# A six-layer local-attention kernel: sine product in one instruction, probabilities scaled in pairs, other step orders

### What is the reference?

```python
def attn_layer(x, Wqkv, qs, ksc, Wo):            # 16 heads of 64, windows of 32 tokens
    q, k, v = heads(x @ Wqkv)                    # [512, 128] @ [128, 3072]
    q = l2norm(q) * qs
    k = l2norm(k) * ksc
    q = q * cos * scale + rotate_half(q) * sin * scale
    k = k * cos / scale + rotate_half(k) * sin / scale
    sim = (q @ [k of the window before, k of this window].T) * 8, masked
    return (softmax(sim) @ v) @ Wo
def ffn_layer(x, g, bln, W1, b1, W2, b2):        # 128 -> 2 x 341 -> 128
    xn = (x - mu) / sqrt(var + 1e-05) * g + bln
    a, gate = split(xn @ W1 + b1)
    return a * gelu(gate) @ W2 + b2
for i in range(6):
    x = attn_layer(shift_tokens(x), ...) + x
    x = ffn_layer(shift_tokens(x), ...) + x
```

### Which lines change?

- The rotary sine part of a step, two VectorE products of 256 elements with the halves swapped, becomes one of 512 with the halves read in reverse order.
- Probabilities are scaled by GpSimd once for each pair of steps, in even steps, and the reciprocal of the sums is taken by VectorE once for each pair, in odd steps; the exponents get four places instead of two.
- The last step of the layer norm, times -0.5 plus the bias, goes from VectorE to ScalarE.
- The order of the pieces within a step is changed on VectorE, ScalarE and TensorE around the feed-forward's parts; `hidden(t2, 1)` moves one step later on VectorE.
- The last feed-forward is cut at 256 tokens instead of 384; some of its parts and two of the three tails move into the last steps of the turns.

```diff
--- before.py
+++ after.py
@@ -165,9 +165,9 @@
...
         neg_max = sb("neg_max", [P, 2, 4])
-        row_sum = sb("row_sum", [P, 2, 4])
-        inv_sum = sb("inv_sum", [P, 2, 4])
-        exps = sb("exps", [P, 2, 4, KT])
+        row_sum = sb("row_sum", [P, SLOTS, 4])
+        inv_sum = sb("inv_sum", [P, DUO, 2 * 4])
+        exps = q_buf[:, 3 * PAIRS * P:4 * PAIRS * P].rearrange("p (a j k) -> p a j k", a=SLOTS, j=4)
         probs = sb("probs", [P, 4, 4, KT])
@@ -303,13 +303,17 @@
...
-        LAST = ((0, 3 * P), (3 * P, TOKENS))
+        LAST = ((0, 2 * P), (2 * P, TOKENS))
         last_in, last_std = sin_part[:, 0, :], sin_part[:, 1, :]
...
             return ps[:, p, 0:LAST[p][1] - LAST[p][0]]
+
+        def tail_bank(b):
+
+            return PS_FF if b == BATCHES - 2 else PS_QKT
@@ -556,12 +560,13 @@
...
                 if in_body(nominal, u, s, WEIGH):
-                    G, g = K - WEIGH, (s - WEIGH) % SLOTS
-                    pool.wait_ge(inv_sum_ready, G + 1)
-                    after(pool, pT_ready, (G - 4) // DUO + 1)
-                    pool.tensor_tensor(probs[:, g, :, :], exps[:, g % 2, :, :],
-                                       inv_sum[:, g % 2, :].rearrange("p (j k) -> p j k", k=1)
-                                       .to_broadcast([P, 4, KT]), ALU.mult).then_inc(probs_ready, 1)
+                    pair, g = (K - WEIGH) // DUO, (s - WEIGH) % SLOTS - 1
+                    pool.wait_ge(inv_sum_ready, pair + 1)
+                    after(pool, pT_ready, pair - 1)
+                    pool.tensor_tensor(probs[:, g:g + DUO, :, :].rearrange("p a j k -> p (a j) k"),
+                                       exps[:, g:g + DUO, :, :].rearrange("p a j k -> p (a j) k"),
+                                       inv_sum[:, g // DUO, :].rearrange("p (j k) -> p j k", k=1)
+                                       .to_broadcast([P, 2 * 4, KT]), ALU.mult).then_inc(probs_ready, 1)
@@ -608,7 +613,6 @@
...
-                normed_probs(it, nominal, u, s, K)
                 if s == 1:
@@ -762,11 +766,11 @@
...
                     act.wait_ge(neg_max_ready, G + 1)
-                    after(act, probs_ready, G - 1)
+                    after(act, probs_ready, G // DUO - 1)
                     for j in range(4):
-                        last = act.activation(exps[:, s % 2, j, :], ps[:, scores_bank(s), j * KT:(j + 1) * KT], ACT.Exp,
+                        last = act.activation(exps[:, s, j, :], ps[:, scores_bank(s), j * KT:(j + 1) * KT], ACT.Exp,
                                               bias=neg_max[:, s % 2, j:j + 1],
-                                              accum_out=row_sum[:, s % 2, j:j + 1])
+                                              accum_out=row_sum[:, s, j:j + 1])
                     last.then_inc(exp_ready, 1)
@@ -810,15 +814,24 @@
...
+            def normed_input(t):
+
+                act.wait_ge(scaled_ready, t + 1)
+                act.activation(ff_in[:, :], ps[:, PS_FF, :], ACT.Identity, bias=ln_b_sb[:, 0:1], scale=-0.5
+                               ).then_inc(ff_norm_ready, 1)
+
             def even_slot(it, nominal, u, s, K, t1, t2):
+                if (nominal, u, s) != (TURNS, 2, 2):
+                    turned_probs(it, nominal, u, s, K)
+                if t2 is not None and (u, s) == (0, 0):
+                    normed_input(t2)
+                if (u, s) == (2, 2) and nominal < TURNS - BATCHES:
+                    split_next(1, it)
                 if t2 is not None and (u, s) == (1, 0):
...
                     next_tokens(it, nominal, u, s)
-                turned_probs(it, nominal, u, s, K)
-                if (u, s) == (2, 2) and nominal < TURNS - BATCHES:
-                    split_next(1, it)
                 if (u, s) == (2, 0) and nominal < TURNS - BATCHES:
@@ -827,11 +840,15 @@
...
                 square_chunk(it, nominal, u, s, K)
+                if (nominal, u, s) == (TURNS, 2, 2):
+                    last_square(0)
...
                 exponents(it, nominal, u, s, K)
+                if (nominal, u, s) == (TURNS, 2, 1):
+                    turned_probs(it, nominal, 2, 2, K + 1)
                 outputs_out(it, nominal, u, s)
@@ -867,9 +884,8 @@
...
             turns(act, slot)
-            last_square(0)
+            last_seed(0)
             last_square(1)
-            last_seed(0)
             last_seed(1)
@@ -1003,7 +1019,8 @@
...
                     dve.wait_ge(exp_ready, K - SCORE + 1)
-                    dve.reciprocal(inv_sum[:, s % 2, :], row_sum[:, s % 2, :]).then_inc(inv_sum_ready, 1)
+                    dve.reciprocal(inv_sum[:, s // DUO, :], row_sum[:, s - 1:s + 1, :].rearrange("p a j -> p (a j)")
+                                   ).then_inc(inv_sum_ready, 1)
@@ -1018,11 +1035,9 @@
...
                     dve.wait_ge(tables_ready, ct + 1)
-                    for h in range(2):
-                        part = rot_table(ct, 1 if cs < 2 else 3, cu)[:, :, h * HALF:(h + 1) * HALF]
-                        last = dve.tensor_tensor(swapped[:, :, h, :], halves[:, :, 1 - h, :],
-                                                 part.to_broadcast([P, 8, HALF]), ALU.mult)
-                    last.then_inc(sin_ready, 1)
+                    dve.tensor_tensor(swapped, halves[:, :, ::-1, :],
+                                      rot_table(ct, 1 if cs < 2 else 3, cu).rearrange("p o (x d) -> p o x d", x=2)
+                                      .to_broadcast([P, 8, 2, HALF]), ALU.mult).then_inc(sin_ready, 1)
@@ -1095,11 +1110,6 @@
...
-            def normed_input(t):
-
-                dve.wait_ge(scaled_ready, t + 1)
-                dve.tensor_scalar(ff_in[:, :], ff, -0.5, ln_b_sb[:, 0:1], ALU.mult, ALU.add).then_inc(ff_norm_ready, 1)
-
             def block_output(t):
@@ -1109,30 +1119,31 @@
...
                 largest(it, nominal, u, s, K)
-                if t2 is not None and (u, s) == (0, 0):
-                    normed_input(t2)
                 sine_products(it, nominal, u, s, K)
...
                     hidden(t2, 0)
+                cosine_product(it, nominal, u, s, K)
+                norm_floor(it, nominal, u, s, K)
+                rotary_sum(it, nominal, u, s, K)
                 if t2 is not None and (u, s) == (0, 0):
                     gate(t2, 0)
-                if t2 is not None and (u, s) == (1, 0):
-                    hidden(t2, 1)
-                cosine_product(it, nominal, u, s, K)
-                inverse_sums(it, nominal, u, s, K)
-                norm_floor(it, nominal, u, s, K)
-                rotary_sum(it, nominal, u, s, K)
+                if t1 is not None and (u, s) == (3, 0):
+                    block_input(t1)
                 if t1 is not None and (u, s) == (3, 2):
                     inverse_std(t1, 0)
-                if t1 is not None and (u, s) == (3, 0):
-                    block_input(t1)
                 if t2 is not None and (u, s) == (2, 0) and nominal < TURNS:
                     block_output(t2)
+                if (nominal, u, s) == (TURNS, 1, 2):
+                    tail(0)
+                if (nominal, u, s) == (TURNS, 2, 0):
+                    last_input(0)
...
                 largest(it, nominal, u, s, K)
+                if t2 is not None and (u, s) == (1, 1):
+                    hidden(t2, 1)
                 sine_products(it, nominal, u, s, K)
@@ -1141,17 +1152,20 @@
...
                     gate(t2, 2)
-                cosine_product(it, nominal, u, s, K)
                 if t1 is not None and (u, s) == (3, 1):
...
                     hidden(t2, 2)
+                cosine_product(it, nominal, u, s, K)
                 if t1 is not None and (u, s) == (3, 3):
...
                 rotary_sum(it, nominal, u, s, K)
+                if (nominal, u, s) == (TURNS, 2, 1):
+                    tail(1)
+                    last_centre(0)
@@ -1181,7 +1195,7 @@
...
                 dve.wait_ge(tail_pe, b + 1)
-                dve.scalar_tensor_tensor(tiles[b], ps[:, 5 + b, :].rearrange("p (t c) -> p t c", c=DIM),
+                dve.scalar_tensor_tensor(tiles[b], ps[:, tail_bank(b), :].rearrange("p (t c) -> p t c", c=DIM),
                                          tanh_gates[:, 1:2], tiles[b], ALU.mult, ALU.add).then_inc(tail_dve, 1)
@@ -1251,25 +1265,22 @@
...
             turns(dve, slot)
-            last_input(0)
             last_input(1)
-            last_centre(0)
             last_centre(1)
-            tail(0)
             last_normed(0)
-            tail(1)
-            last_gate(0, 0)
             last_normed(1)
-            last_gate(0, 1)
-            last_gate(0, 2)
+            for j in range(len(HID_PARTS)):
+                last_gate(0, j)
             block_output(TURNS - 2)
...
                 last_gate(1, j)
-            tail(2)
-            for p in range(len(LAST)):
-                for j in range(len(HID_PARTS)):
-                    last_hidden(p, j)
-                last_output(p)
+            for j in range(len(HID_PARTS)):
+                last_hidden(0, j)
```

(55 more changed lines are left out.)

### What does the profiler show before the change?

How to read it: one execution, slowest core, us unless ns; L and a number is a source line. 1 busy time by engine, 2 the same in 40 slices (tenths; PEclk the granted TensorE clock), 3 DMA queues, 4 the chain that set the end, 5 groups by cost and what they waited for, 6 DMA issues and landing times.

```text
span 1758.8 us, 78319 instructions
## 1 busy us (share of the span) xinstructions
PE 1616.6 (92%) x30202; PEld 1140.1 (65%) x30202; DVE 1459.0 (83%) x3464; ACT 1359.4 (77%) x4742; POOL 1327.1 (75%) x1263
## 2 busy tenths in 40 slices
PE   5689999999999999899999999999999999989987
PEld 4566666666666666666666666666666666667664
DVE  8788887887988888878879788888798798888864
ACT  3387877877878878778788688787797887887872
POOL 2499878787788788787887787887878877868750
PEclk9799999999999999999999999999999999999999
DMA  4122222222222222222222222222222222222221
GB/s 117 26 70 56 64 62 53 60 75 63 58 64 60 53 69 68 64 53 59 63 53 73 66 63 52 57 63 72 66 57 63 54 50 68 56 57 56 51 47 34
DMA packets 205153, 106.19 MB, mean 60 GB/s; under 512 B 33910, under 2 KB 202356, under 8 KB 204788
## 3 DMA queue, kind: packets, MB, share of 16 engines
q1 hardware_dynamic: 202676, 100.14, 23.5%
q10 hardware_dynamic: 2112, 1.05, 0.2%
HBM read 18.38 MB, written 1.05 MB: 11 GB/s over the span
## 4 chain that ended last, share of the span: by engine, by line
PE 52%; DVE 14%; issue 13%; ACT 11%; POOL 6%; SPq 4%; DMA 1%; DVEq 0%; ACTq 0%; POOLq 0%
PE ps L1521 15%; PE ps L1533 7%; PE ps L1409 6%; PE ps L1458 6%; PE ps L1378 5%; PE ps L1573 3%; ACT exps L767 3%; POOL inv_norm L571 3%; PE ps L1445 3%; PE ps L1552 2%; DVE sin_part L1023 2%; POOL rotated L580 2%; PE ps L1369 2%; ACT L741 2%; ACT L740 2%
## 5 line engine op out<-in xcount | busy, mean ns | idle before, releaser
L571 POOL TENSOR_TENSOR inv_norm<-norm_floored,minus_half 128x16 f32<-128x16 f32 x192 | 557.1, 2902 | 274.9 <-DVE norm_floored L1041 267.1
L767 ACT ACTIVATE exps<-ps,neg_max 128x64 f32<-128x64 f32 x1536 | 465.5, 323 | 112.2 <-DVE neg_max L1000 105.3
L580 POOL TENSOR_TENSOR rotated<-rotated,inv_norm 128x512 f32<-128x512 f32 x384 | 401.1, 1045 | 0.1
L767 ACT ACTIVATION_READ_ACCUMULATOR exps<-ps,neg_max 128x1 f32 x1536 | 328.0, 214 | 0.0
L1521 PE MATMUL ps<-wqkv_high,shifted_low 128*128 128x512 f32 x576 | 309.2, 537 | 19.1 <-DVE rotated L1061 17.4
L1023 DVE TENSOR_TENSOR sin_part<-ps,rot 128x256 f32<-128x256 f32 x768 | 286.6, 415 | 5.7 <-ACT squares L799 5.0
L562 POOL TENSOR_TENSOR probs<-exps,inv_sum 128x256 f32<-128x256 f32 x384 | 236.0, 615 | 72.6 <-DVE inv_sum L1006 72.6
L1458 PEld LDWEIGHTS ps<-const,rotated 128*128 128x128 f32 x1536 | 191.0, 141 | 137.8 <-issue 90.8
L799 ACT ACTIVATE squares<-ps 128x512 f32<-128x512 f32 x384 | 239.2, 623 | 38.6 <-PE ps L1521 29.9
L1052 DVE TENSOR_TENSOR ps<-ps,rot 128x512 f32<-128x512 f32 x384 | 264.3, 688 | 0.0
L1061 DVE TENSOR_TENSOR rotated<-ps,sin_part 128x512 f32<-128x512 f32 x384 | 260.8, 679 | 0.4 <-issue 0.3
(11 more groups left out here) (180 smaller groups left out, 2753.1 us busy)
## 6 DMA issues: line engine op xcount, KB each, us to landing
v_moved<-v_tokens SPq DMA_DIRECT2D x768, 64.0 KB, 2.1
v_moved<-v_tokens SPq DMA_DIRECT2D x764, 32.0 KB, 1.9
wqkv_raw<-in_L_ffn_Wqkv_dram SPq DMA_DIRECT2D x48, 192.0 KB, 2.6
wo_sb<-in_L_ffn_Wo_dram SPq DMA_DIRECT2D x6, 512.0 KB
shifted<-stream SPq DMA_DIRECT2D x24, 128.0 KB, 2.3
shifted<-stream SPq DMA_DIRECT2D x24, 127.8 KB, 2.4
w_sb<-in_L_ffn_W_dram SPq DMA_DIRECT2D x6, 341.0 KB
x_tok<-in_x_dram ACTq DMA_DIRECT2D x4, 256.0 KB, 5.2
```

The lines of the kernel that those rows point to most:

```text
L571: pool.tensor_tensor(inv_norm[:, n, :], norm2_floored[:, n, :], minus_half[:, :], ALU.pow).then_inc(inv_norm_ready, 1)
L580: pool.tensor_tensor(rotated[:, cs, :].rearrange("p (h d) -> p h d", h=8), rotated[:, cs, :].rearrange("p (h d) -> p h d", h=8), inv_norm[ ...
L767: last = act.activation(exps[:, s % 2, j, :], ps[:, scores_bank(s), j * KT:(j + 1) * KT], ACT.Exp, bias=neg_max[:, s % 2, j:j + 1], accum_ ...
```

### How fast was the old version?

| what | value |
|---|---|
| time, median of 3 runs | 1761.36 us (1758.24 to 1767.63) |
| the profiled execution | 1760.59 us, span 1758.8 us, granted TensorE clock 0.988 |
| TensorE busy | 1616.6 us (92%) |
| VectorE busy | 1459.0 us (83%) |
| ScalarE busy | 1359.4 us (77%) |
| GpSimd busy | 1327.1 us (75%) |
| chain that ended last, by engine | PE 52%, DVE 14%, issue 13%, ACT 11%, POOL 6% |

### Did it help?

The kernel now needs 1.4% less time.

The changed kernel took 1736.12 us, the median of 4 runs (1732.97 to 1743.23), against 1760.09 us for the kernel before on the same chip (4 runs, 1758.24 to 1767.63). The ratio is 0.9861, with a 95% interval of 0.9828 to 0.9893: 24 us less. The profiled executions were 1760.59 and 1732.97 us, 27.6 us apart, so the traces show a little more than the medians.

What follows compares the result with a forecast made beforehand. TensorE was taken to set the pace in the steady part, though not everywhere. Savings of 1.1 us a turn net over 24 turns (26 us) and 5 us at the end gave 1761 - 26 - 5 = 1730 us, range 1707 to 1752.

Steps and rivals of the forecast that it cites:

- the normed input: Layer norm's last step, once a turn in VectorE's chain: moving it to ScalarE takes 0.74 us from VectorE.
- The wait for the exponents ahead of the norm floor: VectorE, even steps: goes with half of the 16 reciprocals, which give 1.3 us at most; no size of its own.
- The chain through VectorE, once a turn, as the place where its work counts: About twelve microseconds on VectorE each turn; of 3 to 4 us saved, only about 1 us a turn counts.
- The way to the other side: ScalarE waits for the scaled input, paired probabilities reach TensorE later: 0.8 us more a turn, about 1776 us; slower, chance 0.07.
- One sine product: VectorE, each step: one product at 688 ns for two of 415 ns saves 1.0 to 2.2 us a turn.
- The step orders: ScalarE's copies ahead of the GELU, TensorE's second product earlier: a little more of the waits around the gates.
- The end: Last turn's product and what follows, in series: 256 tokens in either half and two earlier transposes save about 5 us.

### Why was the prediction right, and where its steps were not?

The prediction said 1730 us, with 1707 to 1752; the kernel took 1736.1 us, 24 us less than before where 31 us less was forecast. Its two sums were near: 26 us in the turns and 5 us at the end, where the traces show 21.7 us between the first and the last GELU (which runs once in each of the 24 turns) and 4.8 us after the last. In part that is luck. The 26 us were 1.1 us in every turn; measured were 0.7 us in each of seventeen ordinary turns and 2.0 us in each of the five in which one layer gives way to the next (border turns), and the savings behind them were not those that the sum was made of.

The largest single cause of the measured gain is that VectorE's reciprocal of the softmax sums no longer stands ahead of the norm floor (the maximum of the squared norms with a small constant) in even steps. The reciprocal waits for ScalarE's exponents; the floor needs none of them, and GpSimd's power of 2.9 us needs the floor. The kernel before with only the paired reciprocals and probabilities, which take the reciprocal out of even steps, took 1746.4 us against 1760.4 us, 14 us less. That edit changes the place and the number of instructions; the place was also moved alone. With single reciprocals in the changed kernel, moving the even step's reciprocal from ahead of the floor to behind the rotary sum brought the time from 1745.4 to 1733.3 us, with the same instructions. The two were timed on different chips; as shares of the kernel before beside them it is 0.9900 to 0.9851, or 9 us. Pairing itself is not needed for the gain in the changed kernel; it removes the wait because the only reciprocal left stands in odd steps.

The ordinary turns, with 11.7 of the 21.7 us, have other causes. Put back one at a time, the parts lengthened the seventeen together by 7.1 us (the normed input), 4.0 us (the orders) and 1.4 us (the two sine products), and shortened them by 1.5 us (single reciprocals and probabilities): 11.0 us in all.

- **The wait for the exponents ahead of the norm floor.** The prediction named it, but gave it no term of its own and spread it evenly over the turns. It counts where two layers meet. There ScalarE waits for the shifted tokens (17.4 us in four waits before, 28.4 us in five after), the transfers of which are issued behind those of the next layer's feed-forward weights. Before, the wait passed through the reciprocal to the floor and to GpSimd, which stood 4.7 us; the border turns took 71.6 us on average against 68.1 us for the others. After, they took 69.6 us against 67.4 us. With the pairs alone the five gave 13.9 us, and the other seventeen 2.8 us. This is the term that was mis-sized. In ordinary turns GpSimd's longest wait for the floor was 4.2 or 4.3 us with the reciprocal ahead of it in the changed kernel and 2.2 to 3.1 us with it behind, and the seventeen took the same 1145 us either way. VectorE took its instructions in the order of its list: at the fourth border before, the reciprocal started at 1268.09 us after 3.58 us of waiting, and the floor, which lacked nothing, at 1268.19 us behind it. The Trainium skill states this on "DVE: scalar operands, raw-bit mode, write accounting and state across instructions", section "5. Flops that outlive an instruction": "The DVE's queue is one in-order queue", and the trace agrees. The lower clock takes part: with the reciprocal ahead of the floor in the changed kernel, a border turn at full clock was 1.3 us longer than after, and three at 0.95 of it were 3.6 to 5.1 us longer.
- **The chain through VectorE, once a turn, as the place where its work counts.** Put at about 1 us a turn of VectorE's savings (sine product, reciprocals, normed input). Of the three only the normed input was worth something in an ordinary turn: with it alone back on VectorE the kernel took 1741.9 us, 5.8 us more than the changed kernel, and the trace has 0.42 us more in an ordinary turn, though the instruction takes 0.74 us. The intervals of the two totals overlap; two executions with the same granted clock of 0.990 took 1742.4 and 1734.4 us. ScalarE's new instruction waits 11.8 us in seventeen turns for VectorE. The way to the other side, ScalarE's wait making each turn 0.8 us longer (1776 us), did not come about: each of the 22 turns measured became shorter.
- **One sine product.** The price was right: 684 ns, where the cosine product's 688 ns was expected. The worth was not: with the two products back, VectorE was busy 23 us more, the kernel took 1737.8 us, within the spread of the changed kernel's 1736.1, and an ordinary turn was 0.08 us longer. The saving was 1 us a turn of VectorE (1.0 to 2.2 were taken), and mostly slack.
- **The step orders.** The prediction expected a little of the waits around the gates. With all the old orders back the kernel took 1737.2 us: by the traces, the new ones shorten an ordinary turn by 0.23 us (4.0 us in seventeen) and lengthen the border turns by 2.4 us together, and what is left is within the spread of the totals.
- **The end.** Put at about 5 us, for an even cut of the last feed-forward and two of the batches' last transposes moved into the turns; the trace shows 4.8 us, with the last product at 1.74 us in place of 2.79. The part wasn't taken out by itself, so how much each piece gave is open, but every kernel with the new end took 43.2 to 45.1 us from the last GELU on, those with the old end 49.1 and 49.4 us.

The parts do not add up singly in the totals, since each total is uncertain by some 5 us; what is shown is the order of size. The pairs taken out alone cost 7 us by the ratios and 9 us by the medians, added alone they gave 14 us.

### What carries over to other kernels?

In an engine's list, look for an instruction that waits for another engine and has behind it one that does not, above all if that one releases a long instruction elsewhere; put the wait behind it, or do it in half as many places. Look at the slowest period of a loop rather than at the mean: here five turns of 22 held nearly half of the gain between the first and the last GELU, and transfers of the tokens that came late stood behind them. A long wait is not yet a cost: the same wait of GpSimd for the floor was free in ordinary turns. Busy time taken from an engine that is waiting anyway buys little, as 23 us of VectorE's bought 0.08 us an ordinary turn here.

### What did the runs show of the hardware?

- An instruction on VectorE that reads the two halves of each head in reverse order (a negative step in the third dimension) takes 684 ns for 512 elements a partition from PSUM, as much as the cosine product with none (690 ns). Two of 256 take 415 ns each, but 0.75 us from the start of the first to the end of the second.
- A reciprocal of 8 elements a partition takes 194 ns, one of 4 elements 169 ns: twice the elements cost 25 ns more. GpSimd's multiplication of 512 elements took 1,044 ns, that of 256 elements 615 ns, so one for the pair saved 0.19 us.
- GpSimd's power of 16 elements a partition takes 2.90 us, more than four times what VectorE's products take for 512 elements (0.69 us), so what releases it is worth more care than its size suggests.
- A border stall with a low clock beside it: a mean granted clock of 0.95 in 74 us around the stall where the reciprocal stood ahead of the floor, 1.00 where it stood behind. Of one kernel's executions, those with the lower mean clock were the longer ones: 1732.97 us at 0.992, 1743.23 us at 0.981.
